# Folding the exponentials on VectorE before their softmax sums, and taking the sums of two units together

### What does this kernel compute?

```python
q = (x @ Wq + bq)...; k = (x @ Wk + bk)...; v = (x @ Wv + bv)...
scores = jnp.einsum('bhqd,bhkd->bhqk', q, k) / np.sqrt(HEAD_DIM)
attn = jax.nn.softmax(scores, axis=-1)
ctx = jnp.einsum('bhqk,bhkd->bhqd', attn, v)
return ctx @ Wo + bo
...
x = x + attention(layernorm(x))
x = x + ffn(layernorm(x))     # ffn: down(silu(gate(x)) * up(x))
```

### Which lines change?

VectorE adds, after every fourth step, the exponentials of four steps: PT tiles 4g, 4g+1 to 4g+2, 4g+3 (128x2048, bf16), then the two halves of that (128x1024, bf16). TensorE multiplies by ones only these folded tiles, for two units together, in two iterations out of eight. The copy of every second unit takes the context only; the copy of the others takes the sums of the two units before with it, and one reciprocal (128x256) serves both. An exponential now waits for the fold that frees its ring tile; the values lie without gaps, and the ones have a tile of their own.

```diff
+        def sum_part(k):
+            p, r = divmod(k - 11, 8)
+            if 0 <= p < 31 and r < 2:
+                return p, r
+            return None
...
-            def softmax_sums(n):
-                u, st = divmod(n, 8)
+            def softmax_sums(p, i):
+                if p == 0 and i == 0:
+                    e.wait_ge(g_ones, 1)
+                e.wait_ge(v_fold, 4 * p + 3 + i)
                 for k2 in range(2):
-                    for hh in range(2):
-                        c = hh * 512 + k2 * 256
-                        r = 64 * k2 + 32 * hh
-                        m = e.matmul(CT_BANK[r:r + 32, 256:512],
-                                     V128(2 * st + k2)[:, 64:96], PT(n)[:, c:c + 256],
-                                     start=False, stop=(st == 7), skip_group_check=True)
-                m.then_inc(p_ctx, 1)
+                    for par in range(2):
+                        for hh in range(2):
+                            c = hh * 512 + k2 * 256
+                            r = 64 * par + 32 * hh
+                            m = e.matmul(CT_BANK[r:r + 32, 256:512], onesb[:],
+                                         PSUM4(4 * p + 2 * par + i)[:, c:c + 256],
+                                         start=False, stop=(i == 1 and k2 == 1),
+                                         skip_group_check=True)
+                m.then_inc(p_sum, 1)
...
+            e.wait_ge(v_ctu, 64)
+            softmax_sums(31, 0)
+            softmax_sums(31, 1)
             e.wait_ge(a_exp, 512)
...
                 e.wait_ge(p_score, n + 1)
+                if n >= 8:
+                    e.wait_ge(v_add, n // 4 - 1)
                 e.activation(PT(n), (PS_A, PS_B, PS_C)[n % 3][:], AF.Exp, bias=0.0,
...
             def copy_context(u):
-                e.wait_ge(p_ctx, 8 * u + 8)
+                e.wait_ge(p_ctx, u + 1)
                 if u >= 4:
                     e.wait_ge(v_nm, 2 * (u - 4) + 2)
-                e.tensor_copy(CTU(u), CT_BANK).then_inc(v_ctu, 1)
+                if u % 2 == 0:
+                    e.wait_ge(p_sum, u)
+                    e.tensor_copy(CTU(u), CT_BANK).then_inc(v_ctu, 1)
+                else:
+                    e.tensor_copy(CTU(u)[:, 0:256], CT_BANK[:, 0:256]).then_inc(v_ctu, 1)
+
+            def fold(g):
+                e.wait_ge(a_exp, 4 * g + 4)
+                e.wait_ge(v_fold, g)
+                e.tensor_tensor(PFOLD, PT2(4 * g), PT2(4 * g + 2),
+                                ALU.add).then_inc(v_add, 1)
+                if g >= 6:
+                    e.wait_ge(p_sum, 2 * ((g - 6) // 4) + 1 + (g - 6) % 2)
+                e.wait_ge(v_add, g + 1)
+                e.tensor_tensor(PSUM4(g), PFOLD[:, 0:1024], PFOLD[:, 1024:2048],
+                                ALU.add).then_inc(v_fold, 1)
+
+            def divide(what, i):
+                if what == "rec":
...
+                    e.reciprocal(REC(i), CTU(2 * i + 2)[:, 256:512]).then_inc(v_rec, 1)
+                else:
...
+                    for n, r in enumerate((0, 64)):
+                        e.tensor_mul(CTXT(qh, pj)[r:r + 64, qq * 256:qq * 256 + 256],
+                                     CTU(i)[r:r + 64, 0:256],
+                                     REC(i // 2)[s:s + 64, :]).then_inc(v_nm, 1)
+                        e.wait_ge(v_nm, 2 * i + n + 1)
...
             for k in range(258):
-                for m in sum_steps(k):
+                for m in ctx_steps(k):
                     if m % 8 == 7:
                         copy_context(m // 8)
...
-                if k in DIV_AT:
-                    divide(*DIV_AT[k])
+                if fold_group(k) is not None:
+                    fold(fold_group(k))
+                for what, i in DIV_AT[k]:
+                    divide(what, i)
```

More of the change, by code:

```diff
@@ L76, in build_program @@
         identb = sbuf("identb", [P, P], BF16)
+        onesb = sbuf("onesb", [P, 32], BF16)
         bq2b = sbuf("bq2b", [P, 16], F32)
@@ L111, in build_program @@
         p_score, p_ctx, p_w, p_wo = sem("p_score"), sem("p_ctx"), sem("p_w"), sem("p_wo")
+        p_sum, v_add, v_fold = sem("p_sum"), sem("v_add"), sem("v_fold")
         p_prod, p_dn = sem("p_prod"), sem("p_dn")
@@ L122, in build_program @@
                                                  sem("v_norm"), sem("v_val"), sem("v_q"))
-        v_ctu, v_sum, v_rec, v_nm = sem("v_ctu"), sem("v_sum"), sem("v_rec"), sem("v_nm")
+        v_ctu, v_rec, v_nm = sem("v_ctu"), sem("v_rec"), sem("v_nm")
         v_w, v_wst, v_x2, v_x2st = sem("v_w"), sem("v_wst"), sem("v_x2"), sem("v_x2st")
@@ L151, in KT, with VAL, PSUM4 @@
             return bfv((16 + 4 * j2) * KB, 2048)
-        def V128(t):
-            return bfv((32 + 2 * t) * KB, 1024)
+        def VAL(t):
+            return bfv((32 + t) * KB, 512)
+        PFOLD = bfv(48 * KB, 2048)
+        def PSUM4(g):
+            return bfv((52 + 2 * (g % 6)) * KB, 1024)
         def CTXT(qh, dc):
@@ L176, in PT, with PT2 @@
             return bfv((146 + 2 * (n % 8)) * KB, 1024)
+        def PT2(n):
+            return bfv((146 + 2 * (n % 8)) * KB, 2048)
         def QT(grp, i):
@@ L182, in CTU, with REC @@
             return f32v((170 + 2 * (h % 4)) * KB, 512)
-        def REC(h):
-            return f32v((178 + 2 * (h % 2)) * KB, 512)
+        def REC(p):
+            return f32v((178 + p % 2) * KB, 256)
         BOB = f32v(182 * KB, D)
@@ L338, in ctx_steps, with fold_group @@
             return [m for m in n if 0 <= m < 512]
-        def sum_steps(k):
-            return [m for n in ctx_steps(k) if n % 4 == 3 for m in range(n - 3, n + 1)]
+        def sum_part(k):
[3 more added lines that the diff above has]
+            return None
+        def fold_group(k):
+            for m in ctx_steps(k):
+                if m % 4 == 3:
+                    return m // 4
+            return None
         FILL_AT = {}
@@ L346, in build_program @@
             left = 16
-            w8 = [{1: 3.4, 3: 3.4}.get(len(ctx_steps(k)), 2.4 if sum_steps(k) else 4.4)
-                  for k in ks]
+            w8 = [5.4 - len(ctx_steps(k)) - (0 if sum_part(k) is None else 2) for k in ks]
             for j_, k in enumerate(ks):
@@ L371, in build_program @@
         last_of_tile = {ks[-1] for ks in share.values()}
-        DIV_AT, todo = {}, []
+        DIV_AT, todo, behind = {}, [], 0.0
         for k in range(258):
-            todo += [(m // 8, part) for m in sum_steps(k) if m % 8 == 7 for part in range(2)]
-            if todo and k not in last_of_tile:
-                DIV_AT[k] = todo.pop(0)
+            copied = [m // 8 for m in ctx_steps(k) if m % 8 == 7]
+            behind += 0.7 * len(copied) + 2.0 * (fold_group(k) is not None)
+            behind += 0.9 * (k in last_of_tile)
+            DIV_AT[k] = []
+            while todo and behind < 1.3:
+                DIV_AT[k].append(todo.pop(0))
+                behind += {"rec": 1.8, "mul": 0.9}[DIV_AT[k][-1][0]]
+            behind = max(0.0, behind - 1.9)
+            for u in copied:
+                if u and u % 2 == 0:
+                    todo += [("rec", u // 2 - 1), ("mul", u - 2), ("mul", u - 1)]
         DIV_END = todo
@@ L602, in context @@
                 j2 = units[u][1] // 4
-                if n == 0:
-                    e.wait_ge(g_ones, 1)
                 e.wait_ge(a_exp, n + 1)
@@ L612, in context @@
                             r = 64 * d + 32 * hh
-                            v = (2 * j2 + hh) * P + 32 * d
-                            e.matmul(CT_BANK[r:r + 32, 0:256],
-                                     V128(2 * st + k2)[:, v:v + 32],
+                            v = (2 * j2 + hh) * 64 + 32 * d
+                            m = e.matmul(CT_BANK[r:r + 32, 0:256],
+                                     VAL(2 * st + k2)[:, v:v + 32],
                                      PT(n)[:, c:c + 256], start=(st == 0 and k2 == 0),
                                      stop=(st == 7 and k2 == 1), skip_group_check=True)
-            def softmax_sums(n):
-                u, st = divmod(n, 8)
-                for k2 in range(2):
-                    for hh in range(2):
-                        c = hh * 512 + k2 * 256
-                        r = 64 * k2 + 32 * hh
-                        m = e.matmul(CT_BANK[r:r + 32, 256:512],
-                                     V128(2 * st + k2)[:, 64:96], PT(n)[:, c:c + 256],
-                                     start=False, stop=(st == 7), skip_group_check=True)
-                m.then_inc(p_ctx, 1)
+                if st == 7:
+                    m.then_inc(p_ctx, 1)
+            def softmax_sums(p, i):
+                if p == 0 and i == 0:
+                    e.wait_ge(g_ones, 1)
+                e.wait_ge(v_fold, 4 * p + 3 + i)
+                for k2 in range(2):
+                    for par in range(2):
[7 more added lines that the diff above has]
+                m.then_inc(p_sum, 1)
             def fill_bank_free(f):
@@ L657, in tensor_program @@
                     context(n)
```

(46 more changed lines are left out.)

### What does the profiler show before the change?

How to read it: one execution, slowest core, us unless ns; L and a number is a source line. 1 busy time by engine, 2 the same in 40 slices (tenths; PEclk the granted TensorE clock), 3 DMA queues, 4 the chain that set the end, 5 groups by cost and what they waited for, 6 DMA issues and landing times.

```text
span 1944.9 us, 47496 instructions; the slowest of 8 cores (1926.1 to 1944.9 us)
## 1 busy us (share of the span) xinstructions
PE 1875.4 (96%) x17760; PEld 927.0 (48%) x17760; DVE 1193.3 (61%) x1910; ACT 1096.0 (56%) x1243; POOL 285.2 (15%) x462
## 2 busy tenths in 40 slices
PE   5999999899999999999999999999999999999996
PEld 3544555555555554444444444444444444444442
DVE  5723455555655667666666666666666656677666
ACT  2426899899999936444444444444444443525350
POOL 2011333232123300000000000000000000001014
PEclk9999999999999999999999999999999999999999
DMA  9643657563236676888888777677778686678976
GB/s 242 199 71 56 95 86 101 88 118 58 49 63 109 121 198 174 153 153 152 152 152 155 131 131 132 129 133 132 132 130 132 200 270 206 197 252 229 280 211 211
DMA packets 109997, 290.77 MB, mean 149 GB/s; under 512 B 14032, under 2 KB 42704, under 8 KB 96592
## 3 DMA queue, kind: packets, MB, share of 16 engines
q0 software_dynamic: 48864, 148.92, 45.4%
q1 hardware_dynamic: 60912, 138.81, 22.4%
HBM read 394.64 MB, written 60.82 MB: 234 GB/s over the span
## 4 chain that ended last, share of the span: by engine, by line
PE 91%; DMA 3%; DVE 3%; issue 2%; ACT 1%; DVEq 0%; SPq 0%; ACTq 0%; POOLq 0%
PE PS_C L753 14%; PE PS_B L753 14%; PE PS_A L753 11%; PE PS_D L614 7%; PE PS_D L556 6%; PE PS_B L846 5%; PE PS_C L846 5%; PE PS_D L846 4%; PE PS_A L846 4%; PE PS_D L625 3%; PE PS_B L547 3%; PE PS_D L645 3%; PE PS_A L534 3%; PE PS_A L594 2%; PE PS_C L594 2%; PE PS_B L594 2%
## 5 line engine op out<-in xcount | busy, mean ns | idle before, releaser
L753 PE MATMUL PS_B<-arena 128*128 128x512 bf16 x1280 | 302.4, 379 | 0.3 <-DVE arena L1225 0.3
L753 PE MATMUL PS_C<-arena 128*128 128x512 bf16 x1280 | 292.1, 379 | 0.0
L1001 ACT ACTIVATE arena<-arena 128x1024 bf16<-128x1024 bf16 x160 | 161.3, 1051 | 199.1 <-PE PS_C L846 77.6
L927 ACT ACTIVATE arena<-arena 128x1024 bf16<-128x1024 bf16 x256 | 255.0, 1047 | 0.0
L753 PE MATMUL PS_A<-arena 128*128 128x512 bf16 x1024 | 231.6, 379 | 0.8 <-DVE arena L1303 0.8
L1182 DVE TENSOR_TENSOR arena<-arena 128x1024 bf16<-128x1024 bf16 x320 | 215.3, 681 | 0.0
L753 PEld LDWEIGHTS PS_B<-arena 128*128 128x128 bf16 x1280 | 125.2, 98 | 151.3 <-issue 0.5
L753 PEld LDWEIGHTS PS_C<-arena 128*128 128x128 bf16 x1280 | 125.2, 98 | 151.0
L913 ACT ACTIVATE arena<-PS_A 128x1024 bf16<-128x1024 f32 x171 | 175.1, 1024 | 17.6 <-PE PS_A L594 16.6
L913 ACT ACTIVATE arena<-PS_C 128x1024 bf16<-128x1024 f32 x170 | 174.2, 1025 | 13.2 <-PE PS_C L594 11.8
L913 ACT ACTIVATE arena<-PS_B 128x1024 bf16<-128x1024 f32 x171 | 175.1, 1024 | 11.1 <-PE PS_B L594 9.7
(11 more groups left out here) (137 smaller groups left out, 2417.9 us busy)
## 6 DMA issues: line engine op xcount, KB each, us to landing
arena<-dws SPq DMA_DIRECT2D x288, 256.0 KB, 4.9
arena<-gwt POOLq DMA_DIRECT2D x32, 1024.0 KB, 9.5
arena<-uwt POOLq DMA_DIRECT2D x32, 1024.0 KB, 9.2
dws<-dwt POOLq DMA_DIRECT2D x64, 512.0 KB, 11.5
arena<-xt SPq DMA_DIRECT2D x16, 1024.0 KB, 12.6
arena<-wq POOLq DMA_DIRECT2D x128, 128.0 KB, 4.3
arena<-wo POOLq DMA_DIRECT2D x96, 128.0 KB, 4.0
arena<-xt SPq DMA_DIRECT2D x32, 256.0 KB, 4.5
```

Of the source, the lines that this page charges most:

```text
L753: m = e.matmul(BK(bank), w[:, c * P:(c + 1) * P], factor_x(j, c), start=(first and c == 0), stop=(c == 7), skip_group_check=not first)
L927: e.activation(v, v, AF.Copy, bias=-128.0, scale=1.0).then_inc(a_cen, 1)
L1001: e.activation(dst, RG(ring_of(g, qt)), AF.Copy, bias=c, scale=1.0).then_inc(a_dcen, 1)
```

### How fast was the old version?

| what | value |
|---|---|
| median of 3 runs | 1945.84 us |
| span of the profiled execution, slowest core | 1944.9 us |
| spans of the 8 cores | 1926.1 to 1944.9 us |
| PE, DVE, ACT busy over the span | 96%, 61%, 56% |
| attention's exponentials, first start to last end | about 159.9 to 690.0 us (512 of them) |
| L1085, copy of CT_BANK, 128x512 f32 | 64 of 690 ns |
| L1101, multiply by the reciprocal, 64x256, 220 to 650 us | 106 of 508 ns |
| L1093, sum of the halves, 64x256 f32, 220 to 650 us | 52 of 550 ns |
| L1061, eviction of a query fill, 220 to 650 us | 27 of 735 ns |
| L1109 and L1111, joining an output fill, 220 to 650 us | 12 each, of 692 and 694 ns |

### Did it help?

The kernel now needs 3.3% more time.

The changed kernel takes 2011.26 us (median of 4 runs, 2008.1 to 2244.76) against 1946.99 us in the same series; the ratio is 1.0334, with a 95% interval of 1.0318 to 1.0349. By the ratio that is 65 us more, where 33 us less were forecast. (In most series some runs fell far off, like the 2244.76; the ratios leave these out, and where a median is moved by them the text goes by the ratio.)

A forecast was written before the change was run, and what follows sets the result against it. TensorE was taken to bound the 530 us of exponentials: -42 us of sum matmuls, +7 of waits and +2 at the end gave -33 us, so 1913 us, between 1899 and 1938.

The forecast's parts named there:

- That TensorE bounds the stretch and that 42 us of its work go: Between 160 and 690 us, during 512 exponentials: TensorE sets the time, and fewer sum matmuls take 42 us off the path.
- VectorE's load of 14.7 us for 16 steps (two units): Between 160 and 690 us: folds, copies, reciprocal, multiplications and evictions fill VectorE 14.7 us, against TensorE's 15.25 us, 96% full.
- The term for waits, 7 us: Between 160 and 690 us: TensorE waits for copies and evictions behind folds or reciprocals; 13 us in all, entered as +7.
- That half of the waits cost nothing, as scores can run ahead: Between 160 and 690 us: half of TensorE's 13 us of waits falls where scores could have run ahead at no cost.
- The end adds 2 us: At the stretch's end: the last fold now lies between the last exponential and the output projection, costing 2 us.
- What comes behind 690 us only shifts: After the stretch of exponentials, from 690 us on: everything merely moves in time, with no term in the sum.
- The way to the other side, GpSimd stretching VectorE's work, 1960 us: GpSimd's loads and bias adds stretch folds by a fifth; stage 545 us, kernel 1960 us; chance of slower 0.09.

### Why was the prediction wrong?

It said 33 us faster, 1913 us; the kernel became 65 us slower, 2011 us.

**The main cause.** The change gave ScalarE a wait that it had not had: an exponential may overwrite its tile, one of 8, only after VectorE's fold has read it, and VectorE works in order with the fold queued behind the copy out of CT_BANK and the eviction of a fill, both of which wait for TensorE. In the changed kernel 56 exponentials waited 84.7 us in this way, and TensorE's scores then waited 55 us for exponentials. With the first add reading other data, so that no exponential waited for it, and VectorE's work unchanged, the kernel took 1962.5 us: 47 of the 65 us go with this wait. With the add only moved ahead of copy and eviction, everything computed, it took 1968.5 us.

The size of the adds and the wait work together, and neither accounts for all: an exponential waits for what stands ahead of the first add and for the add's own 1.2 us. With both adds cut to 64 columns and the wait kept the kernel took 1953 us, and the exponentials' waits were 35.9 us. Against the kernel before:

| | adds of full size | adds of 64 columns |
|---|---|---|
| exponentials wait for the fold | +65 us | +8 us |
| no such wait | +17.5 us | -12 us |

So the wait costs 47 us with adds of full size and 20 us with small ones, and the full size costs 57 us with the wait and 30 us without it. Each time in the table has an interval of at most 5 us to either side.

**That TensorE bounds the stretch and that 42 us of its work go: right, nearly in size.** With the wait and the adds' size both taken away, TensorE's busy time in the stretch was 34.8 us less (475.5 against 510.3), and the kernel 12 us faster than before. The rest was idle time (38.0 us against 19.7) and clock. In the changed kernel only 13 us less were seen; the 35 us or so that ran at the lower clock explain at most 18 of the other 29.

**VectorE's load of 14.7 us for 16 steps (two units): right.** The adds were put at 1.21 and 0.68 us and have medians of 1.217 and 0.692 us; VectorE was busy 14.2 us for 16 steps. The step that failed came next: "I take 0.4 us of such waits for 16 steps, 13 us in all, half of it where scores could have run ahead at no cost". The term for waits, 7 us, was mis-sized: TensorE's idle time rose by 69 us in the stretch, with VectorE idle for 132 us. The step counted only TensorE's waits for copies and evictions, which were 24 us (with 6.1 us for a multiplication), and left out the line of the diff that makes exponentials wait for the fold, by which TensorE lost another 55 us. In-order queueing was named, but followed in one direction only: who stands behind a fold, not what a fold stands behind. With the exponentials set free, TensorE's direct waits for VectorE (36 us, 6.1 of them for a multiplication) already raised the idle time by 34 us, five times the 7 us.

**That half of the waits cost nothing, as scores can run ahead: too much.** The three score tiles hold some 1.5 iterations, and of the 84.7 us that exponentials waited 55 us, two thirds, came back as waits of the scores. A fill that ended late, which before cost TensorE its own gap only, now could come back by way of eviction, fold and exponential: a gap of 2.4 us at 315 us was followed by 4.9 us of waiting on ScalarE.

**The end adds 2 us: too small.** 7.2 us lie between the last exponential and the next output projection, against 0.9 us before, so it added 6. The last fold but one had not been started when the exponentials ended, since it stood behind the join of a fill, so two folds (four adds) and four multiplications came there instead of one fold.

**"What comes behind 690 us only shifts": off by 3 us.** It took 1257.0 us against 1254.0; the first 30 matmuls, started behind the idle time of the end, took 9.0 us instead of 6.65, with a granted clock of 0.64 from 753 to 760 us. So the 65 us are 56 in the stretch (13 less of work, 69 more of idle time), 6 at its end and 3 behind it.

**The way to the other side, GpSimd stretching VectorE's work, 1960 us: a real part, but not the main one.** With GpSimd's 32 bias adds cut to 16 columns the changed kernel took 1990 us instead of 2010: 20 us. The forecast had it act by VectorE's mean load, with folds longer by a fifth; they were longer by 9% (22 us), and all of VectorE's instructions by 41 of 453.5 us. It acts through single adds that are over 1 us late while an exponential waits behind them: with the cut these waits fell from 84.7 to 62.3 us.

**What stays open.** The ring of 8 tiles was not made longer, so it wasn't tried how many tiles would make the order harmless. TensorE's remaining 18 us of extra idle time in the kernel with both parts removed are many waits of at most 3.2 us: 15 us for VectorE, of which 7.6 for the copy with the sums and 3.1 of the first output projection for the last multiplication, and 3 us that the profile puts down to nothing. No run shows what it would take to remove them. The 11 us or more of TensorE's busy time in the changed kernel that the clock doesn't explain stay open too, and so does how far the 20 us that come through GpSimd's adds and the 47 us that go with the wait are the same.

### What carries over to other kernels?

When work moves to an engine with idle time, list every wait that the new instructions put on others as well as their length, and for each look at what stands ahead of the releasing instruction in its in-order queue: if that waits for the engine that the change relieves, there is a loop, and a delay in it can come round again. A share of idle time, 23% of VectorE here, doesn't say whether the releasing instruction comes in time. An add that only frees a ring belongs ahead of instructions that wait for others, and one has to see what those then delay: here that gave back 41 of 65 us and moved the wait to the copies.

### What did the runs show of the hardware?

A GpSimd add stops a VectorE instruction that reads two SBUF tensors, for about its own length. The timeline of the changed kernel (L1127 is the first add of a fold, L1703 GpSimd's add of the bias, L948 the exponential):

```profile
463.76 2.68 DVE L1127 TENSOR_TENSOR arena<-arena 128x2048 bf16<-128x2048 bf16 x1
464.07 1.28 POOL L1703 TENSOR_TENSOR arena<-arena 128x512 f32<-128x512 f32 x1
...
466.53 1.02 ACT L948 ACTIVATE arena<-PS_A 128x1024 bf16<-128x1024 f32 x1 [2.55 <-DVE arena L1127]
```

The fold's add took 2.68 us instead of 1.22, which is 1.46 us more, beside a GpSimd add of 1.28 us; the exponential behind it waited 2.55 us. Of the VectorE adds and multiplications on two SBUF tensors 30 were longer than the median of their line by more than 0.1 us, by 41 us in all, and each of the 30 overlapped one of the 32 GpSimd adds; before it was 14 and 19 us, and there TensorE never waited for a multiplication. Six reciprocals of the kernel before, which read one tensor, overlapped such an add and stayed at 1.75 us. With the GpSimd adds cut to 16 columns none of VectorE's adds and multiplications was longer by more than 0.1 us. The Trainium skill, "SBUF — State Buffer", section "SBUF: two separate sides", has the two engines share one pair of ports under "an exclusive lock, not a bandwidth split" that a VectorE instruction with two SBUF inputs needs too; by this the loser stands still for the whole instruction, and here the trace agrees, with 1.3 to 1.7 us lost in 22 of the 30 beside adds of 1.27 to 1.32 us. By the same section the instruction that starts first keeps the ports; here the measurement differs: in 23 of the 30 (these 22, and one that met two adds and lost 2.4 us) VectorE's instruction starts first by the trace, as in the rows above, and it was VectorE that lost, while the GpSimd adds kept their length. In the other seven, which started after the add, 0.4 to 1.1 us were lost.

TensorE's clock fell with its stalls. Windows of the changed kernel, around the 6.1 us in which it waited for the multiplication by the reciprocal (464.4 to 470.5 us):

```profile
465.00:470.00 5.00, 0.00 (x0) 0.00 (x0) 4.55 (x6) 1.94 (x2) 1.38 (x3) 0.79 0.56 77
470.00:475.00 5.00, 4.52 (x54) 1.98 (x56) 0.34 (x1) 1.94 (x2) 1.06 (x2) 0.52 0.16 19
```

TensorE did nothing from 465 to 470 us, and when it started again the granted clock was 0.52, nearly all of it at 1.2 GHz. By the clock records the cores spent between 160 and 760 us (median of 8) 0 us at 1.2 GHz before, 32 us after, 29 us where the exponentials didn't wait for the fold, and 15 us with the adds cut to 64 columns as well. It is not in proportion to the idle time: with the first add moved ahead of copy and eviction it was 34 us, at 54 us of idle time against the changed kernel's 88.8. So a wait can cost more than its length. What the lower clock costs is an estimate: at most half of the time at it, some 16 of the 65 us.
